# Halving the pixel step of a strided activation tile: 64 bytes to 32, with 1 KB store runs in place of 2 KB

## The chip, the cores and the metric

One core of one Trainium2 chip runs the whole program. The metric is the device time in microseconds (us), the median of several runs. Times of single instructions come from one profiled execution.

## The reference

The program is a vision tower in two parts. The first part, the tokenizer, takes 128 images of 64 x 64 x 3, lifts each pixel to 32 channels with a normalisation, and applies four spectral layers to them. The second part is one attention and expert block; nothing of it changes here. A spectral layer is this, cut to what matters:

```
x1 = spectral_conv(h, w1, w2)      # rfft2, 12 x 12 low modes mixed over channels, irfft2
x2 = einsum('bchw,oc->bohw', h, conv_w[i]) + conv_b[i]   # 1 x 1 convolution, 32 -> 32 channels
h  = layer_norm(x1 + x2)           # over the 32 channels of a pixel
if i < 3: h = gelu(h)
```

After the last layer the pixels go through three dense layers (32 to 128 to 64 to 1) with gelu. All is fp32.

## The kernel before

**Passes.** The images are handled in 64 pairs. The tokenizer makes five passes over the pairs: a first one (lift, normalise, first half of a forward transform), three middle ones, and a last one with the dense layers. Between two passes lies a short stage that mixes the spectrum (`pe_mix`, `act_mix`, `dve_mix`). The activation h of a pair is 1 MB. A pass stores it to the DRAM tensor `act_scratch`, and the next pass loads it again for the 1 x 1 convolution. The block stage follows the last pass.

**One pair in a middle pass.** A pair has four chunks, k = 0 to 3, each of 128 partitions x 512 values. TensorE (PE) sums in a PSUM bank `H[k]` the convolution (`conv`, L523 in the profile) and the inverse transform (`inverse_y`, L530). ScalarE (ACT) squares it (L604), VectorE (DVE) reduces the squares (L671), GpSimd (POOL) raises them to the power -1/2 (L933), DVE scales (`normal`, L677) and turns 32 x 32 blocks (`turned`, L684) into `ut`. Then `channels` (L612 here, L397 in the first pass) applies gain, shift and gelu on ACT and writes chunk k into the tile `act_out`; `pixels` (L689, and L469 in the first pass) turns the chunk back on DVE into `act_px` for the forward transform on PE (L543, and L325 in the first pass).

**Layout.** `act_out` and `act_in` are [128, 2048]. Before, a row is (q, x, j, r): q is one of four groups, x one of 32 pixels, j the chunk, r one of four values. All four chunks of a pixel lie together, so the 32 values x that `channels` writes one after the other, or `pixels` reads, lie 16 values apart, which is 64 bytes. In `conv`, for each chunk j and each r, the *stationary* operand of TensorE is 128 columns of `act_in`, again 64 bytes apart; the moving operand is `conv_block`. Each fp32 product shows as two weight loads and two matmuls, so a pair has 4 x 4 x 2 = 32 of each.

**DMA.** All DMAs are issued by SyncE (SP). In a middle pass its order for each pair is: load `act_in` and the spectrum for a later pair (`sp_load`, L257 and L262), store a spectrum (L274), store `act_out` (`sp_store_act`, L269, four DMAs of 32 partitions each). `sp_store_act` waits for all four chunks. In the first pass, `sp_load` loads an image (L248), which `images_turned` (L304) needs in the next pair's step. Tiles come in pairs (p = 0, 1). The order of work on each engine is written out by hand.

**Other code that the prediction reads.** In the mixing stage `turn` (L977) loads as stationary operand 128 columns of `x_in` that lie 13 values (52 bytes) apart; L558 does the same transposition from 128 adjacent columns, and L992 is an fp32 product with 128 adjacent stationary columns. L1287 clears 16 values that lie 33 values (132 bytes) apart, L2130 clears 64 values 65 values (260 bytes) apart; L1289 and L1288 clear 16 and 128 adjacent ones. L842 is a gelu of 512 values written side by side.

Of the kernel before, what the change touches and what calls it, by code (L numbers as in the profile page):

```python
# [16 lines left out]
F32 = mybir.dt.float32  # L17
# [6 lines left out]
C = 32  # L24
# [6 lines left out]
CH = 512  # L31
# [70 lines left out]
def build_tokenizer(nc, io, place, h0, debug=None):  # L102

    pairs = NI // 2
    halves = pairs // 2
    with ExitStack() as ctx:
# [10 lines left out]
            return table[0:r, a:b]  # L117


        act_d = nc.dram_tensor("act_scratch", (pairs, 4, C, 4, CH), F32).ap()  # L120
        x_d = nc.dram_tensor("spectrum_in", (NI, NY, 4 * C * NK), F32).ap()
        y_d = nc.dram_tensor("spectrum_out", (NI, 8 * NY, 8 * T26), F32).ap()

# [130 lines left out]
        def sp_load_act(e, P, p, n):  # L254

            at_least(e, h_ready, 8 * P + 4 * p - 4)
            e.dma_start(act_in[p][:, :], act_d[n].rearrange("q c b f -> (q c) (b f)")).then_inc(ld[p], 16)  # L257

        def sp_load_spectrum(e, p, n):

# [3 lines left out]

        def sp_store_act(e, P, p, n):
            e.wait_ge(act_ready, 8 * P + 4 * p + 4)
            rows = act_out[p][:, :].rearrange("p (q f) -> p q f", q=4)
            for b in range(4):
                e.dma_start(act_d[n][:, :, b].rearrange("q c f -> c q f"), rows[C * b:C * b + C]).then_inc(st_a[p], 16)  # L269

        def sp_store_spectrum(e, P, p, n):
            e.wait_ge(f2_ready, 2 * P + p + 1)
# [18 lines left out]

        PAIRS0 = LAYERS * pairs
        HEAD0 = 4 * PAIRS0

        def pe_first(e, P, p, front, back, back2):
            it = 2 * P + p
# [79 lines left out]
        def act_first(e, P, p, front, back, back2):  # L376
            it = 2 * P + p
            g0 = 4 * it

            def images_out():  # L380
                for u in range(2):
                    e.wait_ge(a_done, 2 * it + u + 1)
                    e.activation(image_t[p][0:96, 128 * u:128 * u + 128], M[u][0:96, 0:128],
                                 ACT.Copy).then_inc(v_ready, 1)

            def squares(c, j):
                e.wait_ge(h_ready, c + 1)
                at_least(e, var_ready, c - 1)
                e.activation(square[j % 2][:, :].rearrange("p (y c) -> p y c", c=C + 1)[:, :, 0:C],
                             H[j][:, :].rearrange("p (y c) -> p y c", c=C), ACT.Square,  # L390
                             scale=float(C) ** -0.5).then_inc(sq_ready, 1)

            def channels(c, q, k, stored):
                e.wait_ge(ut_ready, c + 1)
                if k == 0:
                    at_least(e, st_a[q], 64 * stored)
                e.activation(act_out[q][:, :].rearrange("p (q x j r) -> p j q r x", q=4, x=32, j=4)[:, k],  # L397
                             ut[k % 2][:, :].rearrange("p (q r x) -> p q r x", q=4, r=4), ACT.Identity, bias=shift_col[:, 0:1],
                             scale=gain_col[:, 0:1]).then_inc(act_ready, 1)

            def gather(half, pr):
                e.wait_ge(fx_done, 4 * pr + 2 * half + 2)
                at_least(e, f1_done, 2 * pr)
                e.activation(spread[0:116, :].rearrange("p (c y) -> p c y", c=16)[:, :, 32 * half:32 * half + 32],
                             (TP, TC)[half][0:116, :].rearrange("p (c y) -> p c y", c=16), ACT.Copy).then_inc(gathered, 1)

            def frequencies(u, pr):
                e.wait_ge(f1_done, 2 * pr + u + 1)
                e.activation(f1_sb[:, 416 * u:416 * u + 416].rearrange("p (c t) -> p c t", c=8),
                             M[u][:, :].rearrange("p (c t) -> p c t", c=8)[:, :, 0:52],  # L410
                             ACT.Copy).then_inc(f1_ready, 1)

            def spectrum(q, pr, stored):
                e.wait_ge(f2_done, pr + 1)
                at_least(e, st_x[q], 32 * stored)
                e.activation(f2_sb[q][:, :], M[1][0:112, 0:16 * T26], ACT.Copy).then_inc(f2_ready, 1)

            if back2:
                channels(g0 - 6, p, 2, P - 1)
            if back:  # L420
                squares(g0 - 2, 2)
            if back2:
                gather(0, it - 2)
            if front:
                images_out()
            if back2:
                channels(g0 - 5, p, 3, P - 1)
            if back:
                squares(g0 - 1, 3)
                channels(g0 - 4, 1 - p, 0, P if p else P - 1)  # L430
            if front:
                squares(g0, 0)
            if back2:
                gather(1, it - 2)
            if front:
                squares(g0 + 1, 1)
            if back2:
                frequencies(0, it - 2)
                frequencies(1, it - 2)
            if back:  # L440
                channels(g0 - 3, 1 - p, 1, P if p else P - 1)
            if back2:
                spectrum(p, it - 2, P - 1)

        def dve_first(e, P, p, front, back, back2):
            it = 2 * P + p
            g0 = 4 * it

            def variance(c, j):
                e.wait_ge(sq_ready, c + 1)  # L450
                e.tensor_reduce(var[j][:, :], square[j % 2][:, :].rearrange("p (y c) -> p y c", c=C + 1), AX.X,
                                ALU.add).then_inc(var_ready, 1)

            def normal(c, k):
                e.wait_ge(rstd_ready, c + 1)
                at_least(e, ut_ready, c - 1)
                e.tensor_tensor(unit[k % 2][:, :].rearrange("p (y c) -> p y c", c=C),  # L457
                                H[k][:, :].rearrange("p (y c) -> p y c", c=C),
                                rstd[k][:, :].unsqueeze(2).to_broadcast([128, 16, C]), ALU.mult).then_inc(unit_ready, 1)

            def turned(c, k):
                e.wait_ge(unit_ready, c + 1)
                at_least(e, act_ready, c - 1)
                e.transpose(ut[k % 2][:, :], unit[k % 2][:, :]).then_inc(ut_ready, 1)  # L464

            def pixels(c, q, k):
                e.wait_ge(act_ready, c + 1)
                at_least(e, fx_done, c - 1)
                e.transpose(act_px[k % 2][:, :].rearrange("p (q r x) -> p q r x", q=4, r=4),  # L469
                            act_out[q][:, :].rearrange("p (q x j r) -> p j q r x", q=4, x=32, j=4)[:, k]).then_inc(px_ready, 1)  # L470

            if back2:
                normal(g0 - 6, 2)
                turned(g0 - 6, 2)
                pixels(g0 - 7, p, 1)
                normal(g0 - 5, 3)
                turned(g0 - 5, 3)
                pixels(g0 - 6, p, 2)
            if back:
                variance(g0 - 2, 2)  # L480
                variance(g0 - 1, 3)
                normal(g0 - 4, 0)
                turned(g0 - 4, 0)
            if back2:
                pixels(g0 - 5, p, 3)
            if back:
                normal(g0 - 3, 1)
                turned(g0 - 3, 1)
                pixels(g0 - 4, 1 - p, 0)
            if front:  # L490
                variance(g0, 0)
                variance(g0 + 1, 1)

        def pe_mid(e, P, p, front, back, back2, layer):
# [18 lines left out]
            def conv(j):  # L513
# [3 lines left out]

                    e.wait_ge(y_s, 48 * (layer + 1))
                at_least(e, unit_ready, g0 + j - 3)
                taps = act_in[p][:, :].rearrange("p (x j r) -> p j r x", j=4, r=4)[:, j]  # L520
                rows = H[j][:, :].rearrange("p (q r c) -> p r q c", q=4, r=4)
                for r in range(4):
                    e.matmul(rows[:, r], taps[:, r], conv_block[:, :], start=(r == 0), stop=False, skip_group_check=True)  # L523
# [73 lines left out]
        def act_mid(e, P, p, front, back, back2):  # L597
# [10 lines left out]
            def channels(c, q, k, stored):  # L608
                e.wait_ge(ut_ready, c + 1)
                if k == 0:  # L610
                    at_least(e, st_a[q], 64 * stored)
                e.activation(act_out[q][:, :].rearrange("p (q x j r) -> p j q r x", q=4, x=32, j=4)[:, k],  # L612
                             ut[k % 2][:, :].rearrange("p (q r x) -> p q r x", q=4, r=4), ACT.Gelu, bias=shift_col[:, 0:1],
                             scale=gain_col[:, 0:1]).then_inc(act_ready, 1)

# [49 lines left out]
        def dve_mid(e, P, p, front, back, back2):  # L665
# [20 lines left out]
            def pixels(c, q, k):  # L686
                e.wait_ge(act_ready, c + 1)
                at_least(e, fx_done, c - 1)
                e.transpose(act_px[k % 2][:, :].rearrange("p (q r x) -> p q r x", q=4, r=4),  # L689
                            act_out[q][:, :].rearrange("p (q x j r) -> p j q r x", q=4, x=32, j=4)[:, k]).then_inc(px_ready, 1)  # L690

            if front:
                variance(g0, 0)
# [22 lines left out]
        def pe_last(e, P, p, front, back, back2, layer):  # L716
# [18 lines left out]
            def conv(j):  # L735
# [3 lines left out]

                    e.wait_ge(y_s, 48 * (layer + 1))  # L740
                at_least(e, unit_ready, g0 + j - 1)
                taps = act_in[p][:, :].rearrange("p (x j r) -> p j r x", j=4, r=4)[:, j]
                rows = H[j % 2][:, :].rearrange("p (q r c) -> p r q c", q=4, r=4)
                for r in range(4):
                    e.matmul(rows[:, r], taps[:, r], conv_block[:, :], start=(r == 0), stop=False, skip_group_check=True)  # L745
# [1624 lines left out]
```

## Time and profile before

| | |
|---|---|
| median of 3 runs | 7860.94 us (7855.15 to 7883.78) |
| the profiled execution | 7885.14 us |
| its span, first to last instruction | 7883.3 us |
| TensorE busy | 6990.0 us, 89% |
| VectorE, ScalarE, GpSimd busy | 61%, 57%, 47% |
| TensorE's mean granted clock | 0.937 |
| bytes moved by DMA | 834.98 MB |

"Busy" is the time in which an engine had an instruction in work. A group of the profile gathers all executions of one line, with the total and the mean. PE and PEld are two rows of TensorE: matmuls and weight loads; the two overlap. In a merged row of the timeline the time runs from the start of the first instruction to the end of the last.

### The profile page before, as it was taken

Reading aid. Unit: us, or ns where it says so; the run is one execution under the profiler, and the core shown is the slowest. Engines: PE = TensorE matmul, PEld = TensorE weight load, DVE = VectorE, ACT = ScalarE, POOL = GpSimd, SP = SyncE. Lnnn points to the kernel's source line nnn. Section 1 sums busy time; section 2 is a strip of 40 time slices with the busy share of each in tenths; the row PEclk is TensorE's granted clock in tenths of the full one; section 3 lists DMA queues with packets and bytes.
Section 4 is the critical chain, followed back from the end, with each engine's and each line's share of the span. In section 5 each row is a group of like instructions: output and inputs, shape, how many; then the busy total and the mean of one; then the engine's idle time right before and its main releaser. Section 6 shows DMA issues by size and latency. Waiting matters only on the chain. (4 is left out here: it accounts for less than half of the span.)

```text
span 7883.3 us, 128935 instructions
## 1 busy us (share of the span) xinstructions
PE 6990.0 (89%) x38740; PEld 4436.7 (56%) x38740; DVE 4830.9 (61%) x7185; ACT 4532.2 (57%) x7617; POOL 3738.0 (47%) x1364
## 2 busy tenths in 40 slices
PE   7777799999899999899999899999999958888888
PEld 2322466776667767667666644444444435555555
DVE  7888667777567777567777433333333357777775
ACT  6766556666556666456666466666666634444443
POOL 7888457776367767267777144444444300000000
PEclk7888899999999999999999899999999968888888
DMA  3444456666556666556666511111111153222330
GB/s 84 96 95 97 144 149 151 150 152 148 175 140 151 152 149 147 180 141 151 147 148 151 165 44 44 44 44 44 45 50 44 32 130 70 69 69 69 82 84 8
DMA packets 716421, 834.98 MB, mean 106 GB/s; under 512 B 473033, under 2 KB 514121, under 8 KB 683465
## 3 DMA queue, kind: packets, MB, share of 16 engines
q1 hardware_dynamic: 716360, 834.23, 41.7%
q8 instruction: 31, 0.51, 0.0%
q14 instruction: 30, 0.24, 0.0%
HBM read 477.44 MB, written 356.58 MB: 106 GB/s over the span
## 5 line engine op out<-in xcount | busy, mean ns | idle before, releaser
L933 POOL TENSOR_TENSOR sb_rstd<-sb_var,sb_minus_half 128x16 f32<-128x16 f32 x1280 | 3681.0, 2899 | 2609.8 <-DVE sb_var L671 1285.8
L523 PE MATMUL H<-sb_conv_block,sb_act_in 128*128 128x128 f32 x6144 | 1476.9, 389 | 3.6 <-ACT sb_y_sb L1019 2.0
L523 PEld LDWEIGHTS H<-sb_conv_block,sb_act_in 128*128 128x128 f32 x6144 | 1384.6, 310 | 119.5 <-issue 115.4
L689 DVE STREAM_TRANSPOSE sb_act_px<-sb_act_out 128x512 f32<-128x512 f32 x768 | 778.1, 1032 | 331.0 <-ACT sb_act_out L612 331.0
L612 ACT ACTIVATE sb_act_out<-sb_ut,sb_shift_col,sb_gain_col 128x512 f32<-128x512 f32 x768 | 962.3, 1253 | 10.6 <-DVE sb_ut L684 10.6
L604 ACT ACTIVATE sb_square<-H 128x512 f32<-128x512 f32 x768 | 443.3, 603 | 822.9 <-PE H L530 822.9
L671 DVE TENSOR_REDUCE sb_var<-sb_square 128x16 f32<-128x528 f32 x768 | 531.3, 692 | 593.8 <-ACT sb_square L604 593.5
L2325 POOL TENSOR_TENSOR blk_pos<-blk_pos,blk_mag 128x260 f32<-128x260 f32 x32 | 23.4, 750 | 1318.1 <-ACT blk_mag L1983 1318.1
L884 DVE TENSOR_REDUCE sb_var<-sb_square 128x16 f32<-128x528 f32 x256 | 168.0, 698 | 727.3 <-ACT sb_square L835 727.3
L745 PEld LDWEIGHTS H<-sb_conv_block,sb_act_in 128*128 128x128 f32 x2048 | 465.8, 309 | 205.2 <-issue 198.2
L768 PE MATMUL M<-sb_dense,sb_fc_w 128*64 128x512 f32 x2048 | 525.9, 613 | 51.6 <-ACT sb_dense L842 46.5
L842 ACT ACTIVATE sb_dense<-M,sb_fc_shifted 128x512 f32<-128x512 f32 x512 | 324.2, 684 | 399.3 <-PE H L760 399.3
L684 DVE STREAM_TRANSPOSE sb_ut<-sb_unit 128x512 f32<-128x512 f32 x768 | 534.4, 696 | 7.0
L745 PE MATMUL H<-sb_conv_block,sb_act_in 128*128 128x128 f32 x2048 | 514.8, 395 | 5.9 <-DVE sb_unit L890 5.9
L677 DVE TENSOR_TENSOR sb_unit<-H,sb_rstd 128x512 f32<-128x512 f32 x768 | 505.2, 658 | 10.9 <-POOL sb_rstd L933 10.9
L311 PE MATMUL H<-sb_fc_block,sb_image_t 97*128 97x512 f32 x512 | 360.0, 793 | 120.8 <-DVE sb_unit L457 120.4
L2030 ACT ACTIVATE blk_silu<-bank 114x260 f32<-114x260 f32 x384 | 148.5, 387 | 547.9 <-PE bank L1723 547.8
L530 PE MATMUL H<-sb_v_sb,sb_table 52*128 52x512 f32 x1536 | 434.6, 642 | 0.0
L848 ACT ACTIVATE sb_dense<-M,sb_fc_bias 128x512 f32<-128x512 f32 x512 | 352.2, 688 | 108.4 <-PE M L768 57.4
L509 PEld LDWEIGHTS M<-sb_table,sb_z_in 96*52 96x52 f32 x6144 | 341.3, 128 | 112.2 <-issue 97.4
L397 ACT ACTIVATE sb_act_out<-sb_ut,sb_shift_col,sb_gain_col 128x512 f32<-128x512 f32 x256 | 321.6, 1256 | 141.8 <-DVE sb_ut L464 141.2
L509 PE MATMUL M<-sb_table,sb_z_in 96*52 96x128 f32 x6144 | 380.4, 277 | 15.7 <-DMA sb_z_in<-spectrum_out 15.7
(277 smaller groups left out, 11936.7 us busy)
## 6 DMA issues: line engine op xcount, KB each, us to landing
act_scratch<-sb_act_out SPq DMA_DIRECT2D x1024, 256.0 KB, 4.0
sb_act_in<-act_scratch SPq DMA_DIRECT2D x256, 1024.0 KB, 7.8
spectrum_in<-sb_f_sb SPq DMA_DIRECT2D x512, 78.0 KB, 3.5
sb_x_in<-spectrum_in SPq DMA_DIRECT2D x48, 832.0 KB, 4.3
spectrum_out<-sb_y_sb SPq DMA_DIRECT2D x48, 832.0 KB, 4.5
sb_z_in<-spectrum_out SPq DMA_DIRECT2D x512, 78.0 KB, 6.5
blk_rows_b<-scan_rows SPq DMA_DIRECT2D x128, 260.0 KB, 6.7
blk_rows_bb<-scan_rows SPq DMA_DIRECT2D x128, 260.0 KB, 7.7
```

The costliest lines, as they stand in the source:

```text
L509: mm = e.matmul(M[u][64 * t:64 * t + 52, 128 * g:128 * g + 128], z, gb[:, t], start=True, stop=True, skip_group_check=True)
L523: e.matmul(rows[:, r], taps[:, r], conv_block[:, :], start=(r == 0), stop=False, skip_group_check=True)
L530: e.matmul(H[j][:, :], const("ga")[at:at + 52, :], v_sb[at:at + 52, CH * (j // 2):CH * (j // 2) + CH], start=False, stop=True, skip_group_ ...
L604: e.activation(square[j % 2][:, :].rearrange("p (y c) -> p y c", c=C + 1)[:, :, 0:C], H[j][:, :].rearrange("p (y c) -> p y c", c=C), ACT.S ...
L612: e.activation(act_out[q][:, :].rearrange("p (q x j r) -> p j q r x", q=4, x=32, j=4)[:, k], ut[k % 2][:, :].rearrange("p (q r x) -> p q r ...
L671: e.tensor_reduce(var[j][:, :], square[j % 2][:, :].rearrange("p (y c) -> p y c", c=C + 1), AX.X, ALU.add).then_inc(var_ready, 1)
L677: e.tensor_tensor(unit[k % 2][:, :].rearrange("p (y c) -> p y c", c=C), H[k][:, :].rearrange("p (y c) -> p y c", c=C), rstd[k][:, :].unsqu ...
L684: e.transpose(ut[k % 2][:, :], unit[k % 2][:, :]).then_inc(ut_ready, 1)
L689: e.transpose(act_px[k % 2][:, :].rearrange("p (q r x) -> p q r x", q=4, r=4), act_out[q][:, :].rearrange("p (q x j r) -> p j q r x", q=4, ...
L745: e.matmul(rows[:, r], taps[:, r], conv_block[:, :], start=(r == 0), stop=False, skip_group_check=True)
L768: mm = e.matmul(FC1[w][64 * v:64 * v + 64, :], fc2_w[:, :], dense1[2 * w + v][:, :], start=True, stop=True, skip_group_check=True)
L933: e.tensor_tensor(rstd[j][:, :], var[j][:, :], minus_half[:, :], ALU.pow).then_inc(rstd_ready, 1)
```

## The change

The row of 2048 values is cut into two halves of 1024. Half 0 holds chunks 0 and 1, half 1 holds chunks 2 and 3. Inside a half the order is (q, x, s) with s = 8 values of a pixel, four of each chunk. So the step from one x to the next becomes 8 values, 32 bytes. `act_scratch` gets the matching shape: the load of a partition stays one run of 8 KB on both sides, and each 2 KB run of a store becomes two runs of 1 KB. The number of instructions, their element counts and all waits stay.

```diff
-        act_d = nc.dram_tensor("act_scratch", (pairs, 4, C, 4, CH), F32).ap()
+        act_d = nc.dram_tensor("act_scratch", (pairs, 4, C, 2, 4, 256), F32).ap()
...
-            e.dma_start(act_in[p][:, :], act_d[n].rearrange("q c b f -> (q c) (b f)")).then_inc(ld[p], 16)
+            e.dma_start(act_in[p][:, :], act_d[n].rearrange("q c j b f -> (q c) (j b f)")).then_inc(ld[p], 16)
...
-            rows = act_out[p][:, :].rearrange("p (q f) -> p q f", q=4)
+            rows = act_out[p][:, :].rearrange("p (j q f) -> p j q f", j=2, q=4)
             for b in range(4):
-                e.dma_start(act_d[n][:, :, b].rearrange("q c f -> c q f"), rows[C * b:C * b + C]).then_inc(st_a[p], 16)
+                e.dma_start(act_d[n][:, :, :, b].rearrange("q c j f -> c j q f"), rows[C * b:C * b + C]).then_inc(st_a[p], 16)
...
+        def by_step(tile, k):
+            half = tile[:, 1024 * (k // 2):1024 * (k // 2) + 1024].rearrange("p (q x s) -> p q s x", q=4, x=32)
+            return half[:, :, 4 * (k % 2):4 * (k % 2) + 4]
...
# channels, in the first and the middle passes
-                e.activation(act_out[q][:, :].rearrange("p (q x j r) -> p j q r x", q=4, x=32, j=4)[:, k],
+                e.activation(by_step(act_out[q], k),
...
# pixels, in the first and the middle passes
-                            act_out[q][:, :].rearrange("p (q x j r) -> p j q r x", q=4, x=32, j=4)[:, k]).then_inc(px_ready, 1)
+                            by_step(act_out[q], k)).then_inc(px_ready, 1)
...
# conv, in the middle and the last passes
-                taps = act_in[p][:, :].rearrange("p (x j r) -> p j r x", j=4, r=4)[:, j]
+                taps = act_in[p][:, 1024 * (j // 2):1024 * (j // 2) + 1024].rearrange("p (x s) -> p s x", s=8)[:, 4 * (j % 2):4 * (j % 2) + 4]
```

## Rows read from the trace of the kernel before

**Rows 1.** Stages: us; busy PE, PEld, DVE, ACT, POOL; granted clock, DMA share, GB/s.

```profile
200.00:800.00 600.00, 473.27 (x1673) 177.93 (x1671) 507.38 (x703) 420.53 (x660) 505.76 (x176) 0.82 0.41 95
3000.00:4000.00 1000.00, 925.88 (x5982) 688.32 (x5980) 672.86 (x940) 589.22 (x907) 620.91 (x217) 0.98 0.60 154
4600.00:6200.00 1600.00, 1511.27 (x8810) 751.18 (x8806) 531.68 (x812) 1058.38 (x1738) 668.50 (x232) 1.00 0.16 45
```

**Rows 2.** Timeline, middle pass: start, length, instruction, idle before and its releaser.

```profile
3011.45 0.66 SPq L257 DMA_DIRECT2D sb_act_in<-act_scratch  x1
3012.42 1.92 PE L523 MATMUL H<-sb_conv_block,sb_act_in 128*128 128x128 f32 x8
3021.03 3.57 PEld L523 LDWEIGHTS H<-sb_conv_block,sb_act_in 128*128 128x128 f32 x16 [0.40 <-issue]
3022.05 11.49 POOL L933 TENSOR_TENSOR sb_rstd<-sb_var,sb_minus_half 128x16 f32<-128x16 f32 x4 [4.66 <-DVE sb_var L671]
3028.61 1.91 PE L523 MATMUL H<-sb_conv_block,sb_act_in 128*128 128x128 f32 x8
```

**Rows 3.** Groups by line and shape: total busy us, mean ns, idle before.

```profile
L523 PEld LDWEIGHTS H<-sb_conv_block,sb_act_in 128*128 128x128 f32 x6144 | 1384.6, 310 | 119.5 <-issue 115.4 <-DVE sb_unit L677 4.1
L992 PEld LDWEIGHTS H<-sb_w_mix,sb_x_t 128*128 128x128 f32 x1248 | 158.3, 199 | 61.0 <-DVE sb_w_mix L1043 44.9 <-issue 11.8 <-ACT sb_x_t L1010 3.8
L977 PEld LDWEIGHTS H<-sb_table,sb_x_in 128*128 128x128 f32 x624 | 84.7, 198 | 18.3 <-issue 13.1 <-DVE sb_w_mix L1043 4.8
L558 PEld LDWEIGHTS M<-sb_table,sb_spread 116*128 116x128 f32 x1536 | 154.9, 142 | 256.8 <-issue 252.1 <-ACT sb_spread L619 4.6
L612 ACT ACTIVATE sb_act_out<-sb_ut,sb_shift_col,sb_gain_col 128x512 f32<-128x512 f32 x768 | 962.3, 1253 | 10.6 <-DVE sb_ut L684 10.6
L842 ACT ACTIVATE sb_dense<-M,sb_fc_shifted 128x512 f32<-128x512 f32 x512 | 324.2, 684 | 399.3 <-PE H L760 399.3
L689 DVE STREAM_TRANSPOSE sb_act_px<-sb_act_out 128x512 f32<-128x512 f32 x768 | 778.1, 1032 | 331.0 <-ACT sb_act_out L612 331.0
L684 DVE STREAM_TRANSPOSE sb_ut<-sb_unit 128x512 f32<-128x512 f32 x768 | 534.4, 696 | 7.0
```

**Rows 4.** Timeline, mixing stage: runs of weight loads one behind the other.

```profile
963.71 1.20 PEld L992 LDWEIGHTS H<-sb_w_mix,sb_x_t 128*128 128x128 f32 x10 [0.16 <-issue]
964.82 1.00 PEld L977 LDWEIGHTS H<-sb_table,sb_x_in 128*128 128x128 f32 x8
```

**Rows 5.** Single lines of DVE: duration ns min/median/max, first and last start.

```profile
L1289 DVE MEMSET sb_minus_half<- x1: 72/72/72, 2.4 to 2.4; 128x16 f32 x1
L1287 DVE MEMSET sb_square<- x2: 72/72/72, 2.2 to 2.2; 128x16 f32 x2
L1288 DVE MEMSET sb_ones<- x1: 165/165/165, 2.2 to 2.2; 128x128 f32 x1
L2130 DVE MEMSET blk_dA<- x16: 112/112/112, 6353.5 to 7697.6; 128x64 f32 x16
```

**Rows 6.** DMA: packets, and three issue groups (KB each, median us to landing).

```profile
DMA packets 716421, 834.98 MB, mean 106 GB/s; under 512 B 473033, under 2 KB 514121, under 8 KB 683465
act_scratch<-sb_act_out SPq DMA_DIRECT2D x1024, 256.0 KB, 4.0
sb_act_in<-act_scratch SPq DMA_DIRECT2D x256, 1024.0 KB, 7.8
sb_image_in<-in_x_dram SPq DMA_DIRECT2D x64, 96.0 KB, 3.8
```

**Rows 7.** Timeline of SP's queue and of PE's image turn, first pass.

```profile
507.81 2.87 SPq L269 DMA_DIRECT2D act_scratch<-sb_act_out  x4
510.97 0.93 SPq L248 DMA_DIRECT2D sb_image_in<-in_x_dram  x1
519.52 0.42 PE L304 MATMUL M<-sb_table,sb_image_in 128*96 128x128 f32 x2
521.95 2.87 SPq L269 DMA_DIRECT2D act_scratch<-sb_act_out  x4
```

More of the change, by code:

```diff
@@ L611, in channels @@
                     at_least(e, st_a[q], 64 * stored)
-                e.activation(act_out[q][:, :].rearrange("p (q x j r) -> p j q r x", q=4, x=32, j=4)[:, k],
+                e.activation(by_step(act_out[q], k),
                              ut[k % 2][:, :].rearrange("p (q r x) -> p q r x", q=4, r=4), ACT.Gelu, bias=shift_col[:, 0:1],
@@ L689, in pixels @@
                 e.transpose(act_px[k % 2][:, :].rearrange("p (q r x) -> p q r x", q=4, r=4),
-                            act_out[q][:, :].rearrange("p (q x j r) -> p j q r x", q=4, x=32, j=4)[:, k]).then_inc(px_ready, 1)
+                            by_step(act_out[q], k)).then_inc(px_ready, 1)
             if front:
@@ L741, in conv @@
                 at_least(e, unit_ready, g0 + j - 1)
-                taps = act_in[p][:, :].rearrange("p (x j r) -> p j r x", j=4, r=4)[:, j]
+                taps = act_in[p][:, 1024 * (j // 2):1024 * (j // 2) + 1024].rearrange("p (x s) -> p s x", s=8)[:, 4 * (j % 2):4 * (j % 2) + 4]
                 rows = H[j % 2][:, :].rearrange("p (q r c) -> p r q c", q=4, r=4)
```

## The prediction

> **What bounds the kernel now.** I read first the busy time by stage. In the first pass no engine is full: DVE and POOL are at 84%, PE at 79% under a granted clock of 0.82. In a middle pass PE is busy 926 of 1000 us at a clock of 0.98, DVE 67%, POOL 62%, ACT 59%, the DMA engines 0.60. In the last pass PE is busy 1511 of 1600 us, ACT 66%, DMA 0.16 [rows 1]. So three middle passes and the last one go at the pace of PE, and a saving counts there only if it is PE's.
>
> Then the timeline of a middle pass. The eight matmuls of the same place in two successive pairs start at 3012.42 and 3028.61, so a pair takes 16.19 us. In it are 32 weight loads of the convolution. Sixteen in a row take 3.57 us; less the last one's own 0.31, that is 3.26/15 = 0.217 us from one to the next, and 32 x 0.217 = 6.9 us of the 16.19 [rows 2, 3]. In the mixing stage ten loads of 128 adjacent columns take 1.20 us: (1.20 - 0.20)/9 = 0.111 us [rows 3, 4]. The step of 64 bytes thus costs 0.106 us per load, 3.4 us per pair.
>
> The same step costs elsewhere: `channels` takes 1253 ns against 684 for a gelu of 512 adjacent values (+569; that one reads PSUM, so the figure is rough), `pixels` 1032 against 696 for the same operation on adjacent values (+336) [rows 3]. These are ACT and DVE, with room in the middle passes.
>
> **The change part by part.** Everything turns on one thing that the trace doesn't show: what an access with a step of 32 bytes costs. The bounds are the adjacent rows (the whole extra goes) and the 64-byte rows (nothing goes). Three rows lie between.
>
> First, distance alone isn't what costs. Sixteen values 132 bytes apart are cleared in 72 ns, as sixteen adjacent ones are. Between 16 adjacent values (72 ns) and 128 (165 ns) a value costs 0.83 ns, so 64 adjacent ones would take 112 ns; 64 values 260 bytes apart take 112 ns [rows 5]. These steps are 33 and 65 values, both odd. Second, a step of 52 bytes, 13 values, gives weight loads of 198 ns at a pitch of (1.00 - 0.20)/7 = 0.115 us, close to the 0.111 of adjacent ones; but the same kind of instruction, a transposition, with adjacent columns has 142 ns, so something is paid there too (+56, where 64 bytes pay 310 - 199 = +111) [rows 3, 4]. The picture that fits most of this: the memory of a partition is divided by low address bits, an odd step walks round all parts, and a step of 16 values comes back to the same part each time. If the division repeats every 4 values (16 bytes) or every 8 (32 bytes), a step of 8 values comes back to the same part too and nothing is won. If it repeats every 16 values, a step of 8 alternates between two parts and the extra may go entirely. The rows don't tell these three apart, and two of them say no gain. The +56 at 52 bytes, which mere division would not give, also speaks for a cost of every new place, whatever the step. I take 64-byte prices for the 32-byte step, and keep the other end.
>
> The Trainium skill speaks of this too (SBUF — State Buffer, Specifications (TRN2)): lines of 16 bytes, at least two hits in one needed for full bandwidth, a penalty at each new line. By it both layouts pay alike, since 64 and 32 bytes each open a new line for each value: 7861 us. The trace agrees for the 64-byte rows and for the 52-byte load, not for the 132 and 260-byte clears, which pay nothing.
>
> So, step by step, against the profiled execution's 7885.14 us, of which the span is 7883.3. Convolution loads, 6144 in the middle passes and 2048 in the last: 8192 x 0. `channels`, 1024 x 0; `pixels`, 1024 x 0. The load of `act_in` is one 8 KB run per partition as before: 0. The matmuls' counts and the moving operand stay: 0.
>
> The stores change for certain. Each of the 1024 store DMAs has 128 runs of 2 KB, 131,072 in all; the count of packets between 2 and 8 KB, 683,465 - 514,121 = 169,344, has room for them [rows 6]. They become 262,144 packets of 1 KB. The price of a 1 KB packet isn't in the trace. Lower bound of the extra: nothing, the bytes are the same. Upper bound: each takes as long as a 2 KB one. In the first pass the DMA engines work 0.41 x 16 x 14.14 = 93 engine-us per pair, and the store is most of that, so at most 93 are added, 5.8 us over 16 engines [rows 1, 7]. Issue on SP: four DMAs take 2.87 us; if the time goes with the runs, another 2.87. I take a quarter of it: some 2 us later landing.
>
> What hides it: in a middle pass the load of `act_in` is issued at 3011.45, behind the store, lands 7.8 us later at 3019.3, and is needed by the convolution at 3028.61; the cover is 9.3 us, more than the worst sum 5.8 + 2.87 = 8.7 [rows 2, 6]. The busy share of the engines would go from 0.60 to at worst (0.60 x 16 x 16.19 + 93)/(16 x 16.19) = 0.96, still not the bound. In the first pass, where `sp_load` fetches an image behind the store, issue is at 510.97, landing 3.8 us later at 514.8, use at 519.52: the cover is 4.7 us, above my 2 and below the worst [rows 6, 7]. `act_out` itself is rewritten a pair later. No wait is added to any queue.
>
> On the DMA price a second place of the Trainium skill has a figure (DMA: Bandwidth & Descriptors, Why small descriptors are slow (HBM only)): about 3 cycles of overhead on top of one per 32 bytes. As an estimate from it, two 1 KB runs take 70 cycles where one 2 KB run takes 67, +4%, so about +4 engine-us of the 93, and the landing hardly moves. No row here shows a 1 KB run.
>
> Sum: 0 in all terms; 7885 us for a profiled execution. The median of the runs shown is 24 us below that one, and a forecast of no change is the median, 7861 us.
>
> **The rivals.**
>
> *The step of 32 bytes is free (faster).* For it: the odd steps that cost nothing, so it is collision and not distance. Against: it needs the widest of three divisions, and the cost at 52 bytes. Price: middle passes 6144 x 0.106 = 651 us, last pass 2048 x 0.106 = 217 us. PE's pair falls from 16.19 to 12.8 us, above POOL's 11.49 for the four rows of L933 [rows 2], so the next bound isn't reached, though waits for POOL or ACT can eat up to half: 434 us is the low end. First pass: ACT is relieved of 4 x 0.57 and DVE of 4 x 0.34 us per pair, 3.6 us, on a chain that goes to and fro between them; between 0 and 64 x 3.6 = 231, I take a third, 77. Time: 7861 - 651 - 217 - 77 = 6916 us, from 6760 to 7430.
>
> *Images come late in the first pass (slower).* If runs of 1 KB put back the landing of the image load by more than 4.7 us, `images_turned` waits, and what stands behind it in PE's order, the next lift, waits with it. At the worst shift, 8.7, it is 4.0 us for each of some 63 pairs, 250 us: 8110 us; a shift of 6 gives 82 us, 7943. Against it: the shift must be over twice what I take, and the queue has 7 us of idle time after the image load [rows 7].
>
> *The relief goes only to writes or only to DVE's reads.* Then the middle and last passes stay, since PE sets them, and only part of the 77 us of the first pass comes: 7780 to 7860 us.
>
> **How the numbers follow.** A measurement of this kernel tells no change from one of 0.5%, which is 39 us. No change in the step's price: 0.53, at 7861, its own range 7830 to 7895. Free step: 0.31, at 6916. Partial relief: 0.06, half of it beyond 0.5%. Late images: 0.10. So faster 0.34, same 0.56, slower 0.10. The range has to hold both large cases: from 6850, which leaves out the quickest tail of the free step, to 7905, which leaves out the late images; outside it are about 0.1 and 0.05.
>
> **What would show it.** Right: the L523 and L745 loads at 310 ns, 16 in 3.57 us; L612 at 1250 and L689 at 1030 ns; a pair of 16.2 us; 847,493 packets, of which 776,265 under 2 KB; store landing between 4 and 6 us, and no wait for `image_in` on L304. Wrong in the step: the loads near 199 ns, 16 in under 2 us, L612 near 690 and L689 near 700 ns, PE's busy share down in the middle passes and waits for POOL up. Wrong in the DMA: idle time of PE released by the DMA of `sb_image_in` or `sb_act_in`.

## The result and the profile after

| | before | after |
|---|---|---|
| median (4 runs each) | 7865.5 us (7855.15 to 7883.78) | 8024.76 us (8018.51 to 8030.46) |
| span of the profiled execution | 7883.3 us | 8028.7 us |
| mean granted clock of TensorE | 0.937 | 0.944 |

The ratio is 1.020, 95% interval 1.0177 to 1.0222: the change costs 159 us. The forecast was 7861 us with a range from 6850 to 7905. The runs of before spread over 29 us, more than those of the change (12 us), and its profiled execution (7885.14 us) is 20 us above its median, that of the change 6 us (8030.46). So the two profiled spans differ by 145 us, not by 159.

The costliest groups of the changed kernel, by line and shape, with the same columns as [rows 3]. Its lines stand 4 below those of before (L523 is now L527).

```profile
L527 PE MATMUL H<-sb_conv_block,sb_act_in 128*128 128x128 f32 x6144 | 1597.2, 408 | 2.6 <-ACT sb_y_sb L1023 2.0 <-DVE sb_unit L681 0.5
L527 PEld LDWEIGHTS H<-sb_conv_block,sb_act_in 128*128 128x128 f32 x6144 | 1504.6, 333 | 119.3 <-issue 116.3 <-DVE sb_unit L681 3.0
L616 ACT ACTIVATE sb_act_out<-sb_ut,sb_shift_col,sb_gain_col 128x512 f32<-128x512 f32 x768 | 1009.9, 1315 | 10.1 <-DVE sb_ut L688 9.8
L693 DVE STREAM_TRANSPOSE sb_act_px<-sb_act_out 128x512 f32<-128x512 f32 x768 | 828.6, 1097 | 359.9 <-ACT sb_act_out L616 359.8
L749 PEld LDWEIGHTS H<-sb_conv_block,sb_act_in 128*128 128x128 f32 x2048 | 506.5, 332 | 205.0 <-issue 198.2
```

Every access to the new tiles became longer: a weight load of the convolution 310 to 333 ns, `channels` 1253 to 1315, `pixels` 1032 to 1097 [rows 3]. No instruction count changed, and the idle time in front of the loads is the same (119.5 before, 119.3 now), so nothing new is waited for.

A middle pass, in the timeline and in stages (columns of [rows 1] and [rows 2]):

```profile
3009.75 3.56 SPq L269 DMA_DIRECT2D act_scratch<-sb_act_out  x4
3014.41 2.09 PE L527 MATMUL H<-sb_conv_block,sb_act_in 128*128 128x128 f32 x8
3023.36 3.88 PEld L527 LDWEIGHTS H<-sb_conv_block,sb_act_in 128*128 128x128 f32 x16 [0.40 <-issue]
3031.20 2.07 PE L527 MATMUL H<-sb_conv_block,sb_act_in 128*128 128x128 f32 x8
```

```profile
200.00:800.00 600.00, 453.54 (x1672) 178.21 (x1672) 519.53 (x704) 423.36 (x660) 506.37 (x176) 0.87 0.41 96
3000.00:4000.00 1000.00, 928.60 (x5789) 698.68 (x5786) 664.53 (x910) 582.14 (x878) 598.66 (x209) 0.98 0.58 149
4700.00:6200.00 1500.00, 1418.65 (x8064) 721.16 (x8064) 488.13 (x745) 969.91 (x1594) 611.77 (x213) 1.00 0.16 44
```

Sixteen loads take 3.88 us where they took 3.57, so their pitch, the time from one start to the next, is (3.88 - 0.33)/15 = 0.2367 us where it was (3.57 - 0.31)/15 = 0.2173: +0.0193 before rounding. A pair takes 31.20 - 14.41 = 16.79 us where it took 16.19: +0.60, and 32 loads at +0.0193 give 0.62. PE is as busy as before (929 of 1000 us) at the same clock, and does less in it (5789 matmuls, 5982 before [rows 1]).

The first and last start of the convolution's lines cut the span in stages. L523 (now L527) is the convolution of the middle passes, L745 (now L749) that of the last pass, and the first convolution begins where the first pass has ended (before, then after: duration min/median/max in ns, first and last start in us):

```profile
L523 PEld LDWEIGHTS H<-sb_conv_block,sb_act_in x6144: 291/311/315, 1021.3 to 4379.2; 128*128 128x128 f32 x199
L745 PEld LDWEIGHTS H<-sb_conv_block,sb_act_in x2048: 291/311/316, 4526.6 to 6282.4; 128*128 128x128 f32 x187
```

```profile
L527 PEld LDWEIGHTS H<-sb_conv_block,sb_act_in x6144: 312/334/338, 1023.2 to 4495.3; 128*128 128x128 f32 x199
L749 PEld LDWEIGHTS H<-sb_conv_block,sb_act_in x2048: 312/334/338, 4641.8 to 6435.7; 128*128 128x128 f32 x187
```

Up to the first start +1.9 us. The middle passes go from 3357.9 to 3472.1, +114.2 (6144 x 0.0193 = 119). The last pass goes from 1755.8 to 1793.9, +38.1 (2048 x 0.0193 = 40). The mixing stage between them has -0.9, and what follows the last pass, the block stage above all, -7.9, though nothing changed there (it also took 1586.5 us in the run with 1 KB stores alone, 1600.9 before and 1593.0 after). Together +145.4, the difference of the two spans. In the first pass `channels` and `pixels` became longer too (L397 from 1256 to 1313 ns, L469 from 1013 to 1073), by about 0.5 us a pair, and yet it ends where it did; in its middle the granted clock was 0.87 where it had been 0.82. That the clock made good for it is not shown.

The DMA rows (columns of [rows 6]):

```profile
DMA packets 847492, 834.98 MB, mean 104 GB/s; under 512 B 473032, under 2 KB 776264, under 8 KB 814536
act_scratch<-sb_act_out SPq DMA_DIRECT2D x1024, 256.0 KB, 4.1
sb_act_in<-act_scratch SPq DMA_DIRECT2D x256, 1024.0 KB, 8.6
sb_image_in<-in_x_dram SPq DMA_DIRECT2D x64, 96.0 KB, 3.5
```

### The profile page after: what moved, and what is told of

It is laid out like the page before. It is cut to its first block and busy times, and to the rows that moved or that the text cites. A ratio compares the mean times of both kernels' runs of the same rounds, so it can differ in the third digit from the quotient of the medians.

```text
span 8028.7 us, 128935 instructions
## 1 busy us (share of the span) xinstructions
PE 7109.5 (89%) x38740; PEld 4587.2 (57%) x38740; DVE 4897.9 (61%) x7185; ACT 4583.6 (57%) x7617; POOL 3737.6 (47%) x1364
## 2 busy tenths in 40 slices
DMA packets 847492, 834.98 MB, mean 104 GB/s; under 512 B 473032, under 2 KB 776264, under 8 KB 814536
## 5 line engine op out<-in xcount | busy, mean ns | idle before, releaser
L527 PE MATMUL H<-sb_conv_block,sb_act_in 128*128 128x128 f32 x6144 | 1597.2, 408 | 2.6 <-ACT sb_y_sb L1023 2.0
L527 PEld LDWEIGHTS H<-sb_conv_block,sb_act_in 128*128 128x128 f32 x6144 | 1504.6, 333 | 119.3 <-issue 116.3
L693 DVE STREAM_TRANSPOSE sb_act_px<-sb_act_out 128x512 f32<-128x512 f32 x768 | 828.6, 1097 | 359.9 <-ACT sb_act_out L616 359.8
L616 ACT ACTIVATE sb_act_out<-sb_ut,sb_shift_col,sb_gain_col 128x512 f32<-128x512 f32 x768 | 1009.9, 1315 | 10.1 <-DVE sb_ut L688 9.8
L749 PEld LDWEIGHTS H<-sb_conv_block,sb_act_in 128*128 128x128 f32 x2048 | 506.5, 332 | 205.0 <-issue 198.2
L749 PE MATMUL H<-sb_conv_block,sb_act_in 128*128 128x128 f32 x2048 | 555.4, 415 | 5.7 <-DVE sb_unit L894 5.7
L401 ACT ACTIVATE sb_act_out<-sb_ut,sb_shift_col,sb_gain_col 128x512 f32<-128x512 f32 x256 | 336.0, 1313 | 141.2 <-DVE sb_ut L468 141.2
```

The source lines that it names most:

```text
L616: e.activation(by_step(act_out[q], k), ut[k % 2][:, :].rearrange("p (q r x) -> p q r x", q=4, r=4), ACT.Gelu, bias=shift_col[:, 0:1], scal ...
```

## The experiments

All ratios are to the kernel before, run on the same chip, with a 95% interval. Each edit is shown by its main lines. "Tap pattern" is the slice of `act_in` that becomes a weight load.

### Tiles and runs apart

The changed kernel, with the DMAs of before (values land in other places of `act_scratch`, as in the run after it):

```diff
-        act_d = nc.dram_tensor("act_scratch", (pairs, 4, C, 2, 4, 256), F32).ap()
+        act_d = nc.dram_tensor("act_scratch", (pairs, 4, C, 4, CH), F32).ap()
```

> The changed kernel's tiles (step of 32 bytes) with the stores and the DRAM tensor of the kernel before (runs of 2 KB); values land in other places of the DRAM tensor, so the data of later layers are shuffled, which changes no count and no size. Theory S (the step itself: a 32-byte step costs each strided access more than a 64-byte one): 8025 us, the convolution's weight loads 333 ns, channels 1315 ns, pixels 1100 ns. Rival D (the doubled number of packets disturbs the engines' access to the tile): 7865 us, loads 310 ns.

8037.21 us, 1.0207 (1.019 to 1.0224); loads 333, `channels` 1315, `pixels` 1097 ns, 716,420 packets. The opposite, the tiles of before with stores in 1 KB runs:

```diff
-            rows = act_out[p][:, :].rearrange("p (q f) -> p q f", q=4)
+            rows = act_out[p][:, :].rearrange("p (j q f) -> p j q f", j=2, q=4)
```

> The tiles of the kernel before (step of 64 bytes) with the changed kernel's DRAM tensor and its stores in runs of 1 KB; values are shuffled between places as in the run beside it. Theory S: 7865 us, within 0.5%, loads 310 ns, 847,000 packets. Rival D: 8025 us, loads 333 ns.

7869.44 us, 0.9999 (0.9989 to 1.0009); loads 310, `channels` 1255, `pixels` 1034 ns, 847,492 packets. The whole loss is the tile's, and the doubled number of packets is no part of it.

### Which access

The changed tap pattern alone; `act_out` and both DMAs as before. The convolution reads other taps than the reference's.

```diff
-                taps = act_in[p][:, :].rearrange("p (x j r) -> p j r x", j=4, r=4)[:, j]
+                taps = act_in[p][:, 1024 * (j // 2):1024 * (j // 2) + 1024].rearrange("p (x s) -> p s x", s=8)[:, 4 * (j % 2):4 * (j % 2) + 4]
```

> Only act_in, the convolution's stationary operand, gets the 32-byte step; act_out and all DMAs are those of the kernel before, so the convolution takes its values from other places and the data are not those of the reference. If the loss is TensorE's loads alone, which set the pace of four of the five passes: loads 333 ns, channels 1253 ns, and 7865 + 8192 x about 0.0195 us (the growth of the spacing between two loads, from 3.57 to 3.88 us for sixteen) = 8025 us. If channels and pixels carry part of the loss: less, 7950 us or so.

```profile
L523 PEld LDWEIGHTS H<-sb_conv_block,sb_act_in 128*128 128x128 f32 x6144 | 1504.1, 333 | 118.6 <-issue 115.5 <-DVE sb_unit L677 3.0
L612 ACT ACTIVATE sb_act_out<-sb_ut,sb_shift_col,sb_gain_col 128x512 f32<-128x512 f32 x768 | 971.2, 1265 | 10.3 <-DVE sb_ut L684 10.3
L689 DVE STREAM_TRANSPOSE sb_act_px<-sb_act_out 128x512 f32<-128x512 f32 x768 | 782.1, 1037 | 357.9 <-ACT sb_act_out L612 357.9
```

8031.46 us, 1.0199 (1.0182 to 1.0216), with ACT's and DVE's accesses almost as cheap as before. The 23 ns of PE's loads make the loss by themselves; the longer `channels` and `pixels` of the changed kernel cost nothing that can be measured. In the middle of the first pass, where this kernel has the accesses of before, the granted clock was 0.82 again.

### Other steps in the same place

A step of 16 bytes: one chunk behind the other, four values of a pixel together, store runs of 512 bytes.

```diff
-                taps = act_in[p][:, :].rearrange("p (x j r) -> p j r x", j=4, r=4)[:, j]
+                taps = act_in[p][:, 512 * j:512 * j + 512].rearrange("p (x r) -> p r x", r=4)
```

> Each chunk of the tile for itself, 4 values of a pixel together: step of 16 bytes, store runs of 512 bytes. Theory S as blocks of 256 bytes (an access that opens a new place inside the block of the one before it pays, one that goes to another block doesn't; share that pays 1 - step/256: 0.75 at 64 bytes, 0.875 at 32, 0.94 at 16): going on from the two known points, loads 344 ns, channels 1345 ns, pixels 1130 ns, time 8105 us. Rival P (collision of steps by low address bits, repeat of 4, 8 or 16 values): loads 333 ns or less, time 8025 us or less. More than 8150 us would be the cost of 512-byte runs.

7997.57 us, 1.0157 (1.0139 to 1.0175); loads 327, `channels` 1309, `pixels` 1094 ns. The picture of blocks of 256 bytes, which gives 344 ns and 8105 us, doesn't fit. A step of 68 bytes, 17 values and so odd, in tiles of 2176 values, so that the DMAs move a sixteenth more for `act_in` and `act_out`:

```diff
+                taps = act_in[p][:, :].rearrange("p (x s) -> p s x", s=17)[:, 4 * j:4 * j + 4]
```

> The layout of the kernel before with one unused value behind each 16: step of 17 values, 68 bytes, an odd number of values; runs of 2176 bytes. Rival P (power-of-two steps collide, odd ones don't): loads near 200 ns, channels and pixels near 690 ns, time near 6900 us. Theory S with blocks of 256 bytes: the share that pays goes from 0.75 to 0.73, loads 307 ns, time 7840 to 7865 us.

7905.95 us, 1.0047 (1.003 to 1.0064); loads 314, `channels` 1268, `pixels` 1054 ns. Had collision of low address bits been the cost, this odd step would have been free, with loads near 200 ns. A step of 128 bytes in both tiles (`s=32`), and then one of 256 bytes in `act_in` alone (`s=64`), both in wider tiles of which the DMAs fill the first 2048 values:

> Step of 32 values, 128 bytes, in tiles of twice the width; the DMAs move the first half of each tile only, as many bytes and runs as before, so the data are not those of the reference. Blocks of 256 bytes: half of the accesses pay, loads 265 ns, channels 1130 ns, pixels 900 ns, time near 7500 us. Line theory: loads 310 to 333 ns, time 7860 to 8030 us.

> Only act_in, which the convolution reads as its stationary operand, gets a step of 64 values, 256 bytes, in a tile four times as wide; act_out stays at 64 bytes, and the DMAs move the first quarter of the tile only, so the data are not those of the reference. Blocks of 256 bytes: loads near 199 ns, middle and last pass shorter by up to 3.4 us per pair, time 7050 to 7200 us. Line theory: loads 310 to 333 ns, time 7860 to 8030 us.

128 bytes: 7903.25 us, 1.0036 (1.0023 to 1.0049), loads 311, `channels` 1291, `pixels` 1064 ns. 256 bytes: 7897.28 us, 1.0038 (1.0024 to 1.0052), loads 311. Both kernels also clear their wider tiles at the start:

```profile
3.02 3.47 DVE L1287 MEMSET sb_act_out<- 128x4096 f32 x1 [0.80 <-issue]
L523 PEld LDWEIGHTS H<-sb_conv_block,sb_act_in x6144: 291/313/315, 1038.3 to 4400.6; 128*128 128x128 f32 x199
```

With 128 bytes the first load starts 17.0 us later than before, with 256 bytes 13.3 us later (1034.6), which is about half of the loss in the medians (34 and 28 us). From the first to the last convolution load of the middle passes they take 3362.3 and 3362.5 us against 3357.9. So at 64, 128 and 256 bytes a load pays about the same (310, 311, 311), while 16 and 32 bytes pay more. The blocks of 256 bytes, which give 265 ns at 128 bytes and 199 at 256, are ruled out.

### The cost of an access by its step, measured by itself

Single operations on 128 values of a cleared tile, in the kernel before: loads ahead of the last mixing stage, copies at the setup of ACT and DVE. The additions make the two kernels longer (7939.82 and 7935.89 us, one run each); only the single operations are read.

```diff
+                    for _ in range(4): e.matmul(TC[:, 0:128], probe[:, 0:1024:8], zeros[:, 0:128], start=True, stop=True)
...
+            e.activation(sink[:, :], probe[:, 0:1024:8], ACT.Copy).then_inc(pa, 1)
...
+            e.tensor_copy(sink[:, :], probe[:, 0:1024:8]).then_inc(pd, 1)
```

> The kernel before, with a series of single operations added at two quiet places: copies of 128 values between a tile with a step and one without, on VectorE and on ScalarE, reading or writing with the step, and blocks of four matmuls with 128 stationary columns at the step; steps of 1, 2, 3, 4, 5, 6, 8, 12, 13, 16, 17, 20, 24, 32, 33, 48, 56, 63 and 64 values (4 to 256 bytes). Blocks of 256 bytes: rising up to 4 values, then a fall in proportion to the step, nothing extra at 64 values. Line theory (every new line of 16 bytes costs the same): flat from 4 values on. After the four layouts so far (327 ns at 16 bytes, 333 at 32, 310 at 64, 314 at 68) neither fits well; the series is to give the form.

> The series of single operations again, with the steps between those of the first: 4, 7, 8, 9, 10, 11, 12, 14, 15, 16, 18, 22, 26, 28, 36, 40, 44, 52 and 60 values. If the part above the line cost follows from a division of the memory by 64 bytes: the load is at its lowest (312 ns) at multiples of 16 values alone, the worst steps are 12 and 24 again, and multiples of 8 that are not multiples of 16 (40) lie near 8 (335). If the part is noise of a single record: no order, and 4, 8, 12 and 16 come out otherwise than in the first series.

Loads of the first series, one row a step (min/median/max in ns); the steps are 1, 2, 3, 4, 8, 12, 13, 16, 32 and 33 values. The row behind them, of the same trace, is the transposition `turn`, whose step is 13 values too:

```profile
L1244 PEld LDWEIGHTS TC<-sb_zeros,sb_probe x8: 190/192/192, 4439.8 to 4440.9; 128*128 128x128 f32 x8
L1245 PEld LDWEIGHTS TC<-sb_zeros,sb_probe x8: 196/196/198, 4441.0 to 4441.8; 128*128 128x128 f32 x8
L1246 PEld LDWEIGHTS TC<-sb_zeros,sb_probe x8: 254/261/263, 4441.9 to 4443.1; 128*128 128x128 f32 x8
L1247 PEld LDWEIGHTS TC<-sb_zeros,sb_probe x8: 317/330/330, 4443.3 to 4444.9; 128*128 128x128 f32 x8
L1250 PEld LDWEIGHTS TC<-sb_zeros,sb_probe x8: 332/335/336, 4448.8 to 4450.4; 128*128 128x128 f32 x8
L1251 PEld LDWEIGHTS TC<-sb_zeros,sb_probe x8: 367/369/369, 4450.6 to 4452.5; 128*128 128x128 f32 x8
L1252 PEld LDWEIGHTS TC<-sb_zeros,sb_probe x8: 357/357/360, 4452.8 to 4454.6; 128*128 128x128 f32 x8
L1253 PEld LDWEIGHTS TC<-sb_zeros,sb_probe x8: 311/312/321, 4454.8 to 4456.4; 128*128 128x128 f32 x8
L1257 PEld LDWEIGHTS TC<-sb_zeros,sb_probe x8: 313/313/319, 4462.2 to 4463.8; 128*128 128x128 f32 x8
L1258 PEld LDWEIGHTS TC<-sb_zeros,sb_probe x8: 325/327/328, 4464.0 to 4465.6; 128*128 128x128 f32 x8
L981 PEld LDWEIGHTS H<-sb_table,sb_x_in x624: 188/199/287, 938.7 to 4569.0; 128*128 128x128 f32 x156
```

The steps that matter, from both series, in ns (PE: median of eight loads; ACT and DVE: one copy each):

| step, bytes | PE load | ACT read | ACT write | DVE read | DVE write |
|---|---|---|---|---|---|
| 4 | 192 | 311 | 310 | 228 | 226 |
| 8 | 196 | 313 | 315 | 226 | 229 |
| 12 | 261 | 375 | 371 | 244 | 254 |
| 16 | 330 | 432 | 426 | 273 | 279 |
| 32 | 335 | 437 | 431 | 276 | 282 |
| 48 | 369 | 423 | 423 | 272 | 278 |
| 64 | 312 | 416 | 416 | 268 | 276 |
| 96 | 350 | 520 | 522 | 319 | 326 |
| 128 | 313 | 418 | 416 | 271 | 276 |
| 160 | 432 | 450 | 450 | 284 | 292 |
| 256 | 313 | 419 | 415 | 302 | 309 |

A step of 8 bytes is free on all three engines within 5 ns; from 16 bytes on no step tried is free. The steps of 5, 13, 17, 33 and 63 values, all odd, load in 321, 357, 315, 327 and 326 ns. For loads and for ACT, multiples of 64 bytes are the cheapest or within 2 ns of it among the steps from 16 bytes on (loads 312, 313, 312 and 313 ns at 64, 128, 192 and 256 bytes); for DVE that ends at 256 bytes. A division of the memory by 64 bytes, the expectation of the second series, would have put 160 bytes near 335 ns: it took 432, so that form fails too.

The same step of 52 bytes costs 357 ns in the load of a product and 199 in that of `turn`. What this step costs thus depends on the kind of operation as well.

### Two values of a pixel together, and one

Each 512 values of a chunk are cut further, in two (step 8 bytes, store runs of 256 bytes) or in four (no step, runs of 128 bytes). `channels` and `pixels` follow with the same patterns on the tile's side. Both kernels compute what the reference does. The edit of the one without a step:

```diff
-        act_d = nc.dram_tensor("act_scratch", (pairs, 4, C, 4, CH), F32).ap()
+        act_d = nc.dram_tensor("act_scratch", (pairs, 4, C, 16, 4, 32), F32).ap()
...
-                taps = act_in[p][:, :].rearrange("p (x j r) -> p j r x", j=4, r=4)[:, j]
+                taps = act_in[p][:, 512 * j:512 * j + 512].rearrange("p (r x) -> p r x", r=4)
```

> The layout that the series of single steps points to: 2 values of a pixel together, step of 8 bytes, at which a load, a copy on VectorE and one on ScalarE took as long as with adjacent values (196 against 190 ns, 226 against 228, 313 against 311). Store runs shrink to 256 bytes, 4096 of them per pair. Line theory (two values per line of 16 bytes suffice): loads 199 ns, channels near 700, pixels near 700 ns, and if the small runs are hidden 6900 to 7200 us. Rival (the small runs bind): DMA share near 1 in the middle passes, PE waits for act_in, 7300 us or more.

> All values x of one channel value side by side, no step at all, store runs of 128 bytes, 8192 of them per pair. Line theory: engine times as with the 8-byte step, loads 190 to 199 ns; the store alone grows. If runs of 256 bytes are hidden and these aren't, slower than the 8-byte step: 7200 us or more.

8 bytes: 7022.83 us, 0.892 (0.8905 to 0.8935); loads 197, `channels` 856 (811 without a step, so a little is left there), `pixels` 685 ns. No step: **7003.27 us, 0.8898 (0.8883 to 0.8913)**, the fastest of all kernels here. Its groups:

```profile
L523 PEld LDWEIGHTS H<-sb_conv_block,sb_act_in 128*128 128x128 f32 x6144 | 734.4, 192 | 127.3 <-issue 118.0 <-DVE sb_unit L677 9.2
L612 ACT ACTIVATE sb_act_out<-sb_ut,sb_shift_col,sb_gain_col 128x512 f32<-128x512 f32 x768 | 622.5, 811 | 104.9 <-DVE sb_ut L684 104.9
L689 DVE STREAM_TRANSPOSE sb_act_px<-sb_act_out 128x512 f32<-128x512 f32 x768 | 510.8, 684 | 0.9 <-ACT sb_act_out L612 0.9
L745 PEld LDWEIGHTS H<-sb_conv_block,sb_act_in 128*128 128x128 f32 x2048 | 250.9, 193 | 205.2 <-issue 198.2
```

Its first and last convolution loads, its middle pass, its stores, and the waits for POOL (total us, times, longest):

```profile
L523 PEld LDWEIGHTS H<-sb_conv_block,sb_act_in x6144: 186/192/338, 965.8 to 3720.1; 128*128 128x128 f32 x199
L745 PEld LDWEIGHTS H<-sb_conv_block,sb_act_in x2048: 186/192/333, 3868.9 to 5409.6; 128*128 128x128 f32 x187
```

```profile
2600.00:3600.00 1000.00, 909.66 (x7264) 603.28 (x7262) 727.56 (x1148) 629.82 (x1101) 768.82 (x269) 0.98 0.85 185
```

```profile
2921.05 5.75 SPq L269 DMA_DIRECT2D act_scratch<-sb_act_out  x4
2933.95 5.55 SPq L269 DMA_DIRECT2D act_scratch<-sb_act_out  x4
```

```profile
DMA packets 2682500, 834.98 MB, mean 119 GB/s; under 512 B 2570184, under 2 KB 2611272, under 8 KB 2649544
act_scratch<-sb_act_out SPq DMA_DIRECT2D x1024, 256.0 KB, 5.0
```

```profile
DVE sb_unit L677 <- POOL sb_rstd L933: 534.2, 768, 2.5
```

Up to the first load 55.5 us are won, in the middle passes 3357.9 - 2754.3 = 603.6, in the last pass 1755.8 - 1540.7 = 215.1. A pair takes 12.90 us. The four rows of L933 on POOL still take 11.49 of them, and each of the 768 `unit` operations of the middle passes now waits for POOL; before, 9 of them did. With the step of 8 bytes a pair takes 12.92 us, though its 32 loads are 5 ns longer each: what PE's loads give back is nearly used up. Which engine bounds the pair now was not tested.

The 8-byte tiles with 2 KB store runs, that is with the store's and load's DMAs of before (values land in other places of `act_in`):

> The tiles with the 8-byte step, with the DMAs of the kernel before (runs of 2 KB), so that values land in other places and the data are not those of the reference. It shows what the engines alone gain: 6850 to 7150 us. The difference to the correct 8-byte kernel is the price of the 256-byte runs: under 30 us if they are hidden, several hundred if they bind.

7026.16 us, 0.8927 (0.8912 to 0.8942), against 7022.83 with runs of 256 bytes. Eight times as many store runs lie hidden even here. The DMA engines' share in a middle pass is 0.73 with 2 KB runs and 0.82 with 256 bytes. Runs of 128 bytes, 0.85, were not tried against longer ones with the same tiles; the kernel that has them is the fastest.

## Why the prediction was wrong

**The bound: right.** PE's pace sets the middle passes and the last one. The run with the new tap pattern alone loses as much as the whole change, and the kernel without a step wins most of its time there.

**The price of the 32-byte step: wrong, and all of the miss.** The step that failed is "I take 64-byte prices for the 32-byte step", with its terms 8192 x 0, 1024 x 0 and 1024 x 0. The term of the loads measured 8192 x 0.0193 = 158 us, and the medians differ by 159. The terms of `channels` (+62 ns) and `pixels` (+65 ns) are nonzero too, but hidden.

**The bounds of that price: wrong in form.** "The bounds are the adjacent rows and the 64-byte rows" takes for granted that the cost only falls as the step shrinks. It doesn't: 312 ns at 64 bytes, 335 at 32, 330 at 16, then 261 at 12 and 196 at 8. With no case above the 64-byte price the range could not hold the result, and the 0.10 for slower was bought for another mechanism, late images. One row was read for more than it holds: the 52-byte load, 198 ns, belongs to a transposition, and so does the adjacent one of 142 ns beside it (on 116 partitions). A product's load, which is what the convolution has, takes 357 ns at 52 bytes, more than at 64, while the transposition's takes 199 in the same trace. So "close to the 0.111 of adjacent ones" said nothing of the convolution, and the +56 was too small a sign of its price (357 - 192 = 165).

**The picture of low address bits: wrong.** No odd step of four or more values is free, neither in the single loads (315 to 357 ns) nor in a whole kernel (68 bytes: ratio 1.0047, loads 314). The clears of [rows 5], 72 and 112 ns at 132 and 260 bytes, were taken as evidence about reads and copies; a copy on DVE at 132 bytes takes 274 ns to read and 281 to write where an adjacent one takes 228 and 226. Why a clear doesn't pay is not shown; it was no row for the price asked.

**The rule that was set beside it: half right.** What the runs show up to 16 bytes is a cost per new place of 16 bytes: nothing while two values share it (192 and 196 ns), half at three values (261), all at four (330). The Trainium skill (SBUF — State Buffer, Specifications (TRN2)) has lines of 16 bytes, at least two hits in one for full bandwidth, and a penalty at each new line. Up to 16 bytes the runs agree. The conclusion drawn from it, that 32 and 64 bytes pay alike, is off by the 23 ns that decided here. Why steps of 32, 48, 96 and 160 bytes cost more than multiples of 64 was not settled: the second series repeated the 4, 8, 12 and 16 values of the first within a few ns, so it is no noise, and it is not a matter of larger blocks, since loads at 128 and 256 bytes pay what they pay at 64. What the 32-byte step costs is shown; why it costs that stays open.

**The free step: false, but rightly priced.** Forecast for a free step were 651 us in the middle passes, 217 in the last and 77 in the first, with a pair of 12.8 us. Without a step the runs gave 603.6, 215.1 and 55.5 us and a pair of 12.90: 7003 us where 6916 were forecast. The rival failed in its condition, not in its sum; its condition is a step of at most 8 bytes.

**The DMA side: right.** 847,492 packets, of which 776,264 are under 2 KB (forecast 847,493 and 776,265); the store lands after 4.1 us (forecast 4 to 6), four of its DMAs are issued in 3.56 us where they took 2.87, the load of `act_in` lands after 8.6 instead of 7.8, and the image after 3.5. The cover of 9.3 us holds it all, and the 1 KB runs alone give a ratio of 0.9999. The bound "if the time goes with the runs, another 2.87" was wide: 0.69 more for twice the runs, 2.9 more for sixteen times. The second place of the Trainium skill (DMA: Bandwidth & Descriptors, Why small descriptors are slow (HBM only)) made the extra of a 1 KB run small, an estimate of 4%. The landing agrees: 4.0 to 4.1 us.

**Late images: false.** The image's landing, counted from its own issue, didn't get longer (3.8 to 3.5 us). The issue itself stands 3.84 us behind that of the store's first DMA where it stood 3.16, and the image still lands 3.8 us ahead of its use (before: 4.7). PE waits for an image once in either kernel, for the first one (10.7 and 11.8 us).

**The signs named beforehand** covered only a cheaper step ("the loads near 199 ns") and a late DMA. A load of 333 ns was in none of them.

## What to carry to other kernels

- A smaller step is not a cheaper one. For fp32 an access is free of the step's cost only while two values lie within 16 bytes; layouts at 16, 32 or 68 bytes were worse here than the one at 64. So go all the way to 4 or 8 bytes, and let the DMA pay with short runs where it has room: 256-byte stores cost no time here, and the kernel with 128-byte ones gained 11%.
- Where a price is not in the trace, don't take its neighbours as bounds unless a row shows that the cost runs one way between them. The same operation and operand is the row to judge by; a clear said nothing of a load here, and the load of a transposition nothing of a product's.
- Multiply the smallest possible error of a price by its count before you call a term zero: 0.0193 us is 2% of this kernel when PE, its bound, pays it 8192 times.

## What the runs showed of the hardware

- The step of the stationary operand sets the time of an fp32 product's weight load: 192 ns adjacent, 330 at 16 bytes, 432 at 160 bytes, the dearest found. The load of a transposition took 199 at 52 bytes, that of a product 357.
- ACT pays the same way for reading and for writing (311 and 310 ns adjacent, 437 and 431 at 32 bytes, 520 and 522 at 96 bytes).
- Issue of a store DMA on SP grows slowly with its runs: four took 2.87 us with 2 KB runs, 3.56 with 1 KB, 5.75 with 128 bytes.
